# Reordering the work of a pair on four engines in the spectral stage of a vision tower

## The diff under test

All of it is order within the programs of four engines; the arithmetic and the sizes of the instructions stay. POOL does shifts before the fetch and the powers. PE does the first query before the second turn, `turn` writes bank 6 in place of bank 7 and waits for the queries' copy in place of the earlier turn's, `turn_back` comes behind the next pair's queries, and `gates` and `values` become one function behind `turn`. ACT does the first rotation and both query copies of the next pair, then `turned_back` and `turned`, and only then the second rotation. DVE does the next pair's keys between the two collects, `weighted` ahead of `scaled`, and `take` behind the two rotations.

```diff
--- before.py
+++ after.py
@@ -3077,16 +3077,16 @@
                 shifts(1)
                 for p in range(NP):
                     sums(p)
-                    fetch(p + 4)
-                    if p in (5, 10):
-                        rest.power(pool, p // 5 - 1)
                     if p + 1 < NP:
                         angles(p + 1)
                         scales(p + 1)
+                    if p + 2 < NP:
+                        shifts(p + 2)
+                    if p in (5, 10):
+                        rest.power(pool, p // 5 - 1)
+                    fetch(p + 4)
                     if p + 3 < NP:
                         C_.power(pool, p + 3)
-                    if p + 2 < NP:
-                        shifts(p + 2)
                 rest.power(pool, 2)
 
             @block.tensor
@@ -3095,11 +3095,11 @@
 
                     pe.wait_ge(C_.leveled, G * p + G)
                     if p:
-                        pe.wait_ge(c_A, p)
+                        pe.wait_ge(c_q, G * p)
                     for k in range(2):
                         for u in range(G):
                             o = k * C + u * T
-                            ins = pe.transpose(bank(7)[0:CH, o:o + T], h[:, 2 * p + u, k * CH:(k + 1) * CH], ident[0:T, 0:T])
+                            ins = pe.transpose(bank(6)[0:CH, o:o + T], h[:, 2 * p + u, k * CH:(k + 1) * CH], ident[0:T, 0:T])
                     ins.then_inc(p_A, 1)
 
                 def keys(p):
@@ -3171,18 +3171,16 @@
                         if g % 2:
                             ins.then_inc(done, 1)
 
-                def gates(p):
+                def values_and_gates(p):
                     pe.wait_ge(c_oT, 2 * G * (p + 1))
                     if p + 1 < NP:
                         pe.wait_ge(c_x, p + 2)
-                        pe.wait_ge(c_q, G * (p + 1) + 1)
+                        pe.wait_ge(c_q, G * (p + 1) + 2)
                     if p:
                         pe.wait_ge(c_y, p)
                     mixed(p, 1, 1, p_yg)
-
-                def values(p):
-                    if p + 1 < NP:
-                        pe.wait_ge(c_q, G * (p + 1) + 2)
+                    if p + 2 < NP:
+                        pe.wait_ge(c_A, p + 3)
                     mixed(p, 0, 4, p_yv)
 
                 def output(p):
@@ -3195,8 +3193,8 @@
                 turn(0)
                 skips(0)
                 keys(0)
+                queries(0)
                 turn(1)
-                queries(0)
                 for p in range(NP):
                     more = p + 1 < NP
                     running(p)
@@ -3206,13 +3204,12 @@
                     if p:
                         pe.wait_ge(c_mul, 4 * p + 2)
                         output(p - 1)
-                    turn_back(p)
                     if more:
                         queries(p + 1)
-                    gates(p)
+                    turn_back(p)
                     if p + 2 < NP:
                         turn(p + 2)
-                    values(p)
+                    values_and_gates(p)
                 output(NP - 1)
 
             @block.scalar
@@ -3221,7 +3218,7 @@
                     act.wait_ge(p_A, p + 1)
                     if p >= 2:
                         act.wait_ge(p_q, G * (p - 1))
-                    act.copy(hs[0:CH, p % 2, 0], bank(7)[0:CH, 0:2 * C].rearrange("p (k n) -> p k n", k=2)).then_inc(c_A, 1)
+                    act.copy(hs[0:CH, p % 2, 0], bank(6)[0:CH, 0:2 * C].rearrange("p (k n) -> p k n", k=2)).then_inc(c_A, 1)
 
                 def keys(p):
                     act.wait_ge(p_z, p + 1)
@@ -3285,11 +3282,11 @@
                 keys(0)
                 weights(0)
                 act.preload_act_table_set("silu_and_others")
-                turned(1)
                 rotations(0, 0)
                 queries(0, 0)
                 rotations(0, 1)
                 queries(0, 1)
+                turned(1)
                 C_.level(act, 2)
                 for p in range(NP):
                     more = p + 1 < NP
@@ -3299,15 +3296,15 @@
                         skips(p + 1)
                         weights(p + 1)
                         act.preload_act_table_set("silu_and_others")
-                    turned_back(p)
-                    if more:
                         rotations(p + 1, 0)
                         queries(p + 1, 0)
                         queries(p + 1, 1)
+                    turned_back(p)
+                    if p + 2 < NP:
+                        turned(p + 2)
+                    if more:
                         rotations(p + 1, 1)
                     silu(p)
-                    if p + 2 < NP:
-                        turned(p + 2)
                     if p + 3 < NP:
                         C_.level(act, p + 3)
 
@@ -3404,22 +3401,24 @@
                     products(p, 0)
                     products(p, 1)
                     collect(p, 0)
-                    N.then(collect(p, 1))
-                    scaled(p)
                     if more:
                         keys(p + 1)
+                    N.then(collect(p, 1))
+                    if more:
                         weighted(p + 1)
+                    scaled(p)
                     if p:
                         add(p - 1)
                     if p in (4, 9):
                         rest.gather(dve, p // 5)
+                    if more:
+                        rotations(p + 1, 0)
                     if p == 6:
                         settle(0)
+                    if more:
+                        rotations(p + 1, 1)
                     if p + 3 < NP:
                         C_.take(dve, p + 3)
-                    if more:
-                        rotations(p + 1, 0)
-                        rotations(p + 1, 1)
                     gated(p)
                 settle(1)
                 add(NP - 1)
```

## What the kernel has to compute

```python
def _L2_attn_ref(x, W_mem, conv_k, W_q, ...):
    z = conv(x @ W_mem, conv_k)                    # causal, 4 taps
    k_val, s_raw = z[..., :MEM], z[..., MEM:]      # keys and scores
    q_re, q_im = (x @ W_q) split in two
    p_w = exp(clip(score_scale * s_raw, -20, 20) + log_tw)
    kvw = k_val[..., None] * p_w[..., None]
    phi = tanh(tanh_scale * k_val[..., None]) * theta
    re_k, im_k = kvw * cos(phi), kvw * sin(phi)
    den, num_re, num_im = cumsum([p_w, re_k, im_k])
    s_re, s_im = num_re / max(den, 1e-4), num_im / max(den, 1e-4)
    out_re = sum((s_re * qr + s_im * qi) * w_g, axis=-1)
    out_im = sum((s_im * qr - s_re * qi) * w_g, axis=-1)
    gate = sigmoid(x @ gate_W + gate_b)[..., None]
    y_spec = (out_re * norm_scale @ W_re + out_im * norm_scale @ W_im) * gate
    y_val, y_gate = split(y_spec + (x @ skip_down_W @ skip_up_W) * highway_scale)
    return (y_val * silu(y_gate)) @ out_W
```

## The kernel as it stood

| | us |
|---|---|
| median of three | 2728.16 |
| the profiled execution's own time | 2728.52 |
| its span in the profile | 2726.7 |
| spectral stage, in the span | about 1212 to 1560 |
| 1310 to 1370: busy PE, DVE, ACT, POOL of 60 us | 55.89, 57.66, 31.93, 46.66 |
| granted TensorE clock there | 1.00 of full speed |

### One profiled run, no edit

The page is one execution under the profiler, slowest core; times in us unless marked ns, Lnnn a source line. Parts: engine busy times, 40 slices in busy tenths (PEclk is TensorE's granted clock), DMA queues, the critical chain, the costliest instruction groups (busy, mean ns, idle before and its releaser), DMA issues. The chain is left out here.

```text
span 2726.7 us, 47826 instructions
## 1 busy us (share of the span) xinstructions
PE 2258.7 (83%) x18051; PEld 1991.8 (73%) x18051; DVE 1468.6 (54%) x3510; ACT 887.4 (33%) x1919; POOL 904.7 (33%) x816
## 2 busy tenths in 40 slices
PE   8999996699699759978999779998999977563792
PEld 8888884477588649975677669998999966443792
DVE  2677767566577645228998642222432237846313
ACT  0333426422244223335545311111111113754112
POOL 0333225500110343238776314001111136544424
PEclk9998986799899669989999959999999989555796
DMA  9500000150000435530000051003656631001452
GB/s 274 171 1 1 1 1 19 50 173 2 1 2 2 151 103 175 176 110 18 11 10 6 1 214 41 1 1 141 217 208 212 214 105 35 1 1 52 140 175 86
DMA packets 125725, 225.21 MB, mean 83 GB/s; under 512 B 15862, under 2 KB 96306, under 8 KB 118458
## 3 DMA queue, kind: packets, MB, share of 16 engines
q1 hardware_dynamic: 114938, 203.87, 22.4%
q0 software_dynamic: 10560, 18.29, 2.3%
HBM read 169.06 MB, written 53.02 MB: 81 GB/s over the span
## 5 line engine op out<-in xcount | busy, mean ns | idle before, releaser
L2588 POOL COPY bl_swiglu_w<-ahead_w2swiglu_w 128x1152 f32 x53 | 60.7, 1148 | 469.2 <-PE psum L2632 275.7
L2614 PE MATMUL psum<-bl_swiglu_xt,bl_swiglu_w 128*128 128x128 f32 x1272 | 152.9, 278 | 1.7 <-DVE bl_swiglu_hid L2695 1.1
L2658 ACT ACTIVATE bl_swiglu_sg<-psum 128x384 f32<-128x384 f32 x106 | 52.0, 490 | 310.6 <-PE psum L2621 310.6
L2614 PEld LDWEIGHTS psum<-bl_swiglu_xt,bl_swiglu_w 128*128 128x128 f32 x1272 | 151.0, 195 | 2.3 <-issue 2.3
L2685 DVE COPY bl_swiglu_xt<-psum 128x256 f32<-128x256 f32 x53 | 22.5, 425 | 206.6 <-PE psum L2599 206.6
L2670 ACT ACTIVATE bl_gelu_hid<-psum,bl_gelu_w 128x128 f32<-128x128 f32 x270 | 74.5, 375 | 126.1 <-PE psum L2621 123.2
L2632 PE MATMUL psum<-bl_swiglu_w,bl_swiglu_hid 128*128 128x192 f32 x636 | 112.1, 327 | 0.0
L2588 POOL COPY bl_gelu_w<-ahead_w2gelu_w 128x1350 f32 x45 | 61.6, 1371 | 152.1 <-DVE bl_gelu_y L2705 139.1
L2778 PE MATMUL psum<-tower_xT,ahead_shared_w 128*128 128x216 f32 x528 | 103.2, 354 | 9.9 <-SPq L123 9.9
L2823 DVE TENSOR_TENSOR shared_hid<-shared_sg,psum 128x432 f32<-128x432 f32 x66 | 39.9, 604 | 125.2 <-ACT shared_sg L2814 119.6
L2778 PEld LDWEIGHTS psum<-tower_xT,ahead_shared_w 128*128 128x128 f32 x528 | 98.7, 195 | 10.7 <-SPq L123 10.0
(11 more groups left out here) (682 smaller groups left out, 6132.7 us busy)
## 6 DMA issues: line engine op xcount, KB each, us to landing
bl_swiglu_w<-in_swiglu_w SPq DMA_DIRECT2D x53, 1152.0 KB, 5.1
rows_in<-tower_zeros SPq DMA_DIRECT2D x2, 14592.0 KB, 47.8
bl_gelu_w<-in_gelu_w SPq DMA_DIRECT2D x45, 576.0 KB, 3.7
bl_relu_w<-in_relu_w SPq DMA_DIRECT2D x26, 576.0 KB, 3.7
ahead_w2swiglu_w<-in_swiglu_w SPq DMA_DIRECT2D x1, 9216.0 KB
tok_x<-in_x SPq DMA_DIRECT2D x11, 648.0 KB, 12.3
ahead_w2gelu_w<-in_gelu_w SPq DMA_DIRECT2D x1, 5400.0 KB
bl_swiglu_xr<-rows_in SPq DMA_DIRECT2D x53, 96.0 KB, 1.9
```

Of the source, the lines that this page charges most:

```text
L2588: pool.tensor_copy(w2[:, n % DEEP], w2all[:, e, :].rearrange("p e n -> p (e n)")).then_inc(s_w2, 1)
L2614: pe.matmul(up_tile(n, j, i, side), w[:, o:o + 128], xt[:, n % 2, side, :], start=(i == 0), stop=False, skip_group_check=True)
L2658: act.activation(sg[:, j], bank_pair(n, j)[:, 0, 0:3 * BLOCK].rearrange("p (i n) -> p i n", i=3), ACT.Silu).then_inc(s_silu, 1)
```

## On the chip

Run time went up by 0.82%.

The changed kernel took 2748.51 us (median of four runs, 2745.58 to 2753.35), against 2728.32 us before (median of four): ratio 1.0082, 95% interval 1.006 to 1.0102. It is slower by about 20 us. The profiled execution of the changed kernel took 2742.55 us, less than any of the four, so the trace shows one of its faster executions.

The account below looks back on a forecast made before the run. The prediction took the spectral stage's loop, where PE and DVE take turns, to set its length. Eight pairs at +2.8 us and two at +2 add 26 us to 2728.32, giving 2754 us, range 2738 to 2768.

Parts of the forecast that it names:

- The step that the second cosine releases the next products: Spectral-stage loop: ACT's copies delay the cosine to 1358.41; DVE's rotation, `take` and `gated` follow, so products start 3.1 us later.
- The forecast of +2 us for each: Spectral stage, the two pairs after the eight with a `take`: some +2 us each, `take` costing neither kernel anything there.
- The step that the additions get quick, and that it doesn't help: DVE's `take` behind the rotations: additions quick, about 5 us of DVE capacity gained per pair, yet products start later.
- The step that PE's part shrinks by the transposes: PE's way from the products to the end of the queries gets shorter only by turn_back's transposes, some 0.3 us.
- The sum: Whole spectral stage: about +2.8 us for eight pairs with a `take`, some +2 for two after them, 26 us.
- The other side: Spectral loop shrinks to PE's own work, 2.0 us less per pair, 20 us, 2708 us; faster by over 0.3%: 0.14.

## Review

### Why the prediction was right

**The main cause.** The stage is a closed loop of engines, and the change put more work into the loop than it took out. The new order makes ACT copy the transposed result (1.76 us) and the next turn (0.52 us) ahead of the second rotation, and makes DVE do the additions and statistics of `take` behind that rotation, with 3.7 us of idle time ahead of it. In a plain pair the loop grew from 28.80 to 31.19 us: 2.11 us from the end of PE's queries to ACT's second cosine, 0.84 us from there to DVE's next products, less 0.56 us between products and queries. Over the ten intervals that is 20.3 us, of which some 2.6 are a fall of TensorE's clock in three pairs, and the kernel went from 2728.3 to 2748.5 us. Two runs split it. With only DVE's whole program put back the changed kernel took 2736.2 us, so the order on PE, ACT and POOL costs about 8 or 9 us, and the new order on DVE, on top of it, about 12. With only `take` moved to between the two rotations it took 2738.1 us, so the place of `take` alone is worth 10 of those 12.

**The step that the second cosine releases the next products.** It was read off the order of ACT's and DVE's programs, and in the changed kernel it held for the pairs with a `take`: DVE idles 3.67 us until that cosine, and then rotates, takes, gates and multiplies without a gap. Forecast were 3.1 us later behind the queries; measured are 2.11 + 0.84 = 2.95 us. For the last two pairs, which have no `take`, it didn't hold. The forecast of +2 us for each came near (2.0 and 1.5 measured), but there the products wait 0.91 and 1.32 us for PE's running sum, and in the first of the two the lower clock has 0.9 us of the difference.

**The step that the additions get quick, and that it doesn't help.** The forecast was that moving them away from POOL's multiplications saves about 5 us of DVE time per pair. The two slow additions did fall from 6.02 to 0.86 us. But two thirds of it came back elsewhere, which wasn't forecast: the scaling of the result, which now runs beside POOL's multiplications, went from 0.96 to 2.25 us, the weighting from 0.56 to 1.65 us and a 24-element operation from 0.18 to 1.21 us. Net, DVE was busy 1.7 us less per pair (25.64 us in place of 27.33), not 5. These three stand ahead of the idle time and cost nothing. That a quicker `take` is worth little was already in the kernel before, though not nothing: in its pair 7 the same additions took 3.28 us, `take` ended 1.8 us earlier, and the pair was only 0.74 us shorter (28.06 in place of 28.80), as the products then waited 1.28 us for PE's running sum. With `take` moved behind the rotations in the kernel before, the additions were as quick as in the changed one (0.87 us), and the kernel got 13 us slower, 2740.3 us: what that move puts behind the second cosine outweighs what it saves.

**The step that PE's part shrinks by the transposes.** Some 0.3 us were allowed for it, 0.56 us came.

**The sum.** The forecast was 26 us, 20 were measured. The typical pair was only 0.4 us off (+2.8 forecast, +2.39 measured). The larger error is in two pairs that were taken as ordinary: in the kernel before, the intervals of pairs 5 and 6 take 29.98 and 32.17 us, because the norm of the finished tiles stands in the loop there: POOL's power ahead of its multiplications in pair 5 (1.7 us), and DVE's normalising of eight tiles in pair 6 (7.51 us, of which one instruction took 5.48 us and the other seven 0.37 us each). About 1 us of pair 6 is a running sum at the lower clock. In the changed kernel the two take 31.15 and 31.19 us, as the ordinary pairs do: the power stands behind POOL's multiplications, and the normalising takes 3.02 us in DVE's idle time between the rotations. There the change cost 1.2 us and gained 1.0 us, in place of +2.8 twice, which is 5 of the 6 us. That the other eight pairs came out so near (20.1 us, forecast 20.8) is in part luck: the clock, which the forecast put at nothing, added 2.6 us to three of them.

**The other side, and why it failed.** The strongest way to a gain was that DVE's freed time lets the loop shrink to PE's own work, and the kernel to 2708 us. It needs both that `take` leaves the loop and that PE isn't held. The kernel before shows that PE is held even without a `take`: its pairs 8 and 9, which have none, took 28.07 and 27.70 us, and not the 26.8 us to which the loop would have had to shrink. In the changed kernel with `take` between the rotations the first holds, and the kernel still takes 2738.1 us: PE's transposes back now come behind the queries, PE's next turn waits for the queries copy and its gates for turned_back (idle 0.42 and 1.02 us), and the next products wait for the running sum behind them. That gives 29.25 us in its best pairs, not less than the 28.80 us before. Nor can ACT mend it by the other order: with the second rotation ahead of the two copies the gates wait 3.46 us, and the kernel takes 2775.1 us. So once the transposes stand behind the queries, ACT's two copies must lengthen either PE's way to the gates or the way to the second cosine. No run put the transposes alone back ahead of the queries, and none put `take` between the rotations of the kernel before; whether the latter would gain the 0.7 us per pair that pair 7 shows stays open.

**What the slower operations beside POOL rest on.** A DVE operation with both tensors in SBUF got long beside POOL's multiplications (the scaling: 0.96 to 2.25 us); the products, which read one tensor from PSUM, stayed at 0.95 us beside POOL's additions. The Trainium skill, page "SBUF — State Buffer", section "Who interferes with whom", says that a DVE instruction with two SBUF inputs contends with a GpSimd instruction that reads SBUF, and that one with at most one SBUF input, outside the modes of DVE that use both port pairs, doesn't. The trace agrees: the scaling's 0.96 us became 2.25 us in the one case, and the products' 0.95 us stayed in the other.

### What to carry to other kernels

When the engines of a pipeline release each other in a ring, count the ring: write down which instruction ends each wait, and see for each moved piece whether it stands ahead of that wait (free) or behind it (paid in full). Four additions that contention makes four times as long (6.9 us in place of 1.8) can stand in nearly the best place, if the engine would idle there for most of that time, and a saving of busy time is a gain only if it lies in the ring. Look also at the pairs or iterations that carry extra work: their interval can move the other way than the typical one's.

### What the runs showed of the hardware that was not expected

A short wait of PE can cost more than its own length. With the second rotation ahead of ACT's two copies PE was idle 3.46 us ahead of its gates in nine of ten pairs; the granted clock fell within that idle time, and in eight of them the next 24 matmuls took 7.11 to 7.13 us in place of 4.65. With `take` between the rotations, and only 0.42 and 1.02 us idle, the clock fell in some pairs (6.33 us for the same 24, granted clock 0.72) and not in others (4.65 us, clock 1.00), so equal pairs took 30.91 or 29.25 us. In the plain pairs of the changed kernel this dip cost nothing, as PE's gates weren't in the loop: of two pairs of 31.19 us one had a granted clock of 0.95, the other 1.00. There it cost time only where it hit the second running sum, in three pairs. The length of the wait alone doesn't decide. With `take` moved behind the rotations in the kernel before, the clock fell in five pairs after PE had been idle 1.9 to 2.0 us ahead of the second running sum, stayed full in another after 1.89 us, and stayed full in yet another after 3.03 us. What decides in which pairs the clock falls stays open. The Trainium skill, page "TensorE: Matmul & The Clock Gate", section "Part 1: The HAM clock gate", says that the gate passes either half or all of the clock pulses and that activity releases it. The trace agrees on the two levels: the 0.72 of that window is a mix of both, and the 6.33 us lie between the 4.65 us at full clock and twice that.

POOL's multiplications, too, got longer beside DVE's: a pair of them took 3.06 us in the kernel before and 3.77 us in the changed one, where the scaling runs beside it.
